# Centering and router product of the expert stage as two half-height matmuls per token tile

## What was changed

Each image's centering becomes a matmul of its own: the stationary operand is the 64 rows of one image of the token tile, the moving operand has 72 columns (64 of the centering matrix, 8 of the router). Image 0 writes into one PSUM bank, image 1 into the other, four tiles of 72 columns in each. The tables for it are laid out anew: `CENR` holds for both halves of the rows the centering matrix and the folded router columns. The square and the logits read the new layout, and write theirs as before.

```diff
@@ norm_parts
-    both = m.W[:, WAT["CEN"][0]:WAT["CRW"][1]]
-    def centered(n=P):
-        return side.cen[:, :].rearrange("p (t f) -> p t f", t=T)[:, :, 0:n]
+    D = C + E
+    def centered(lo, hi):
+        return side.cen[:, :].rearrange("p (h f) -> p h f", h=2)[:, :, 0:T * D].rearrange(
+            "p h (t f) -> p h t f", f=D)[:, :, :, lo:hi]
...
         for t in range(T):
-            mm = nc.tensor.matmul(centered(P + 2 * E)[:, t, :], xst[:, t * P:(t + 1) * P], both, start=True, stop=True)
+            for h in range(2):
+                q = slice(h * C, (h + 1) * C)
+                mm = nc.tensor.matmul(centered(0, D)[:, h, t, :], xst[q, t * P:(t + 1) * P], m.w("CENR")[q, :],
+                                      start=True, stop=True)
         mm.then_inc(s.cen, 1)
...
-        nc.scalar.activation(tiles(side.sq), centered(), ACT.Square).then_inc(s.sq, 1)
+        nc.scalar.activation(side.sq.rearrange("p (t h c) -> p h t c", t=T, h=2), centered(0, C), ACT.Square).then_inc(s.sq, 1)
...
-        routed = side.cen[:, :].rearrange("p (t f) -> p t f", t=T)[:, :, P:P + 2 * E]
-        nc.vector.tensor_tensor(lg.rearrange("p (t h e) -> p t h e", t=T, h=2), routed.rearrange("p t (h e) -> p t h e", h=2),
-                                rstd_of(four, E), ALU.mult).then_inc(s.lg, 1)
+        nc.vector.tensor_tensor(lg.rearrange("p (t h e) -> p h t e", t=T, h=2), centered(C, D),
+                                rstd_of(four, E).rearrange("p t h e -> p h t e"), ALU.mult).then_inc(s.lg, 1)
@@ softmax_context
-            nc.scalar.copy(m.w("CRW"), m.PS[2][:, 256:256 + 2 * E]).then_inc(tb.folded, 1)
+            nc.scalar.copy(m.w("CENR")[:, C:], m.PS[2][:, 256:256 + E]).then_inc(tb.folded, 1)
...
-            nc.tensor.matmul(m.PS[2][:, 256:256 + 2 * E], m.w("CEN"), tb.w("RW"), start=True, stop=True)
+            nc.tensor.matmul(m.PS[2][:, 256:256 + E], m.w("CEN"), tb.w("RW"), start=True, stop=True)
```

More of the change, by code:

```diff
@@ L40 @@
           ("gamma", 1), ("beta", 1), ("one", 1), ("eps6", 1), ("eps5", 1)]
-WREST = [("CEN", P), ("CRW", 2 * E), ("G8", P), ("AVG", P), ("DIF", P), ("WQ0", P), ("WK0", P), ("WV0T", C), ("BV0", C), ("WQ1", P),
+WREST = [("CEN", P), ("CENR", C + E), ("G8", P), ("AVG", P), ("DIF", P), ("WQ0", P), ("WK0", P), ("WV0T", C), ("BV0", C), ("WQ1", P),
          ("WK1", P), ("BK1", P), ("WV1", P), ("BV1", P), ("WR1", P), ("HEAD", C), ("I2", C), ("VT", P), ("WX", P)]
-MCOLS = [("WE", E // 2 * C), ("RW", 2 * E), ("RB", T * 2 * E), ("PRI", T * 2 * E), ("SEL", 2 * (E // 2) * P),
+MCOLS = [("WE", E // 2 * C), ("RW", E), ("RB", T * 2 * E), ("PRI", T * 2 * E), ("SEL", 2 * (E // 2) * P),
          ("EB", P), ("HI1", 1), ("MID1", 1), ("MID2", 1), ("LO2", 1)]
@@ L1630, in layout @@
     half = np.eye(C, dtype=np.float32) / 2
+    cen = (np.eye(C) - 1.0 / C).astype(np.float32)
     wpk = pack(WAT, WN, {
-        "I": eye, "CEN": twice((np.eye(C) - 1.0 / C).astype(np.float32)),
+        "I": eye, "CEN": twice(cen), "CENR": np.concatenate([both(cen), np.zeros((P, E))], axis=1),
         "G8": twice((ch[:, None] // (C // GROUPS) == ch[None] // (C // GROUPS)).astype(np.float32) * (GROUPS / C)),
@@ L1653, in layout @@
     rows = {"HI1": copy == 1, "MID1": copy == 2, "MID2": (copy == 1) & (piece == 2), "LO2": (copy == 1) & (piece < 2)}
-    rw = np.zeros((2, C, 2, E), np.float32)
-    for h in range(2):
-        rw[h, :, h] = i["L0_ffn_router_w"]
     mpk = pack(MAT, MN, {
-        "WE": i["L0_ffn_expert_w"].reshape(E // 2, P, C).transpose(1, 0, 2), "RW": rw.reshape(P, 2 * E),
+        "WE": i["L0_ffn_expert_w"].reshape(E // 2, P, C).transpose(1, 0, 2), "RW": both(i["L0_ffn_router_w"]),
         "RB": np.broadcast_to(i["L0_ffn_router_b"], (P, T * 2, E)),
```

## The program it belongs to

```python
def _ln_t(v, eps=1e-05):
    m = jnp.mean(v, axis=-1, keepdims=True)
    s = jnp.var(v, axis=-1, keepdims=True)
    return (v - m) / jnp.sqrt(s + eps)

def _L0_ffn_ref(x, router_w, router_b, expert_w, expert_b):
    B, N, D, C, E, K = (8, 4096, 64, 64, 8, 2)
    router_probs = jax.nn.softmax(x @ router_w + router_b, axis=-1)
    top_p, top_i = jax.lax.top_k(router_probs, K)
    top_p = top_p / jnp.sum(top_p, axis=-1, keepdims=True)
    expert_out = jnp.einsum('bnd,edc->bnec', x, expert_w) + expert_b
    gathered = jnp.take_along_axis(expert_out, top_i[..., None], axis=2)
    return jnp.einsum('bnk,bnkc->bnc', top_p, gathered)
...
x = x + _L0_conv_ref(_ln_c(x), ...)
t = _to_tokens(x)
t = t + _L0_ffn_ref(_ln_t(t), ...)
```

## The kernel as it stood

| | |
|---|---|
| median of 3 runs | 809.17 us (807.78 to 809.66) |
| profiled execution, its own time | 810.02 us |
| its span in the trace | 808.2 us |
| TensorE busy, whole span | 695.3 us (86%) |
| VectorE busy | 647.4 us (80%) |
| ScalarE busy | 472.6 us (58%) |
| GpSimd busy | 449.7 us (56%) |
| mean granted TensorE clock | 0.942 |

### Its profile

How to read it: one execution, slowest core, us unless ns; L and a number is a source line. 1 busy time by engine, 2 the same in 40 slices (tenths; PEclk the granted TensorE clock), 3 DMA queues, 4 the chain that set the end, 5 groups by cost and what they waited for, 6 DMA issues and landing times. The chain is left out here.

```text
span 808.2 us, 17264 instructions
## 1 busy us (share of the span) xinstructions
PE 695.3 (86%) x4149; PEld 402.8 (50%) x4176; DVE 647.4 (80%) x1898; ACT 472.6 (58%) x1040; POOL 449.7 (56%) x903
## 2 busy tenths in 40 slices
PE   5999997587699999999999886999995999977980
PEld 3666664223544444444344224777773455536860
DVE  4999997699687887878878755777754999978987
ACT  2666664037677777777775222666660465556980
POOL 3555553434477776777767643655540666650570
PEclk9999998599699999999999996999995999998995
DMA  5222210003444544544444202222200544420019
GB/s 178 76 65 77 66 53 1 27 1 115 127 125 129 129 108 130 129 130 122 112 130 104 53 1 91 80 78 78 78 15 25 186 181 179 162 101 1 1 45 372
DMA packets 40672, 78.00 MB, mean 97 GB/s; under 512 B 5424, under 2 KB 5552, under 8 KB 40496
## 3 DMA queue, kind: packets, MB, share of 16 engines
q1 hardware_dynamic: 40624, 77.46, 30.5%
HBM read 18.71 MB, written 16.78 MB: 44 GB/s over the span
## 5 line engine op out<-in xcount | busy, mean ns | idle before, releaser
L312 POOL TENSOR_TENSOR YA<-YA 128x512 f32<-128x512 f32 x96 | 100.1, 1042 | 106.2 <-DVE YA L299 76.6
L1057 DVE TENSOR_TENSOR YA<-PS,YA 128x512 f32<-128x512 f32 x192 | 125.4, 683 | 23.0 <-PE PS L962 16.1
L266 DVE BATCH_NORM_STATS2 YA<-PS 128x6 f32<-128x64 f32 x768 | 109.3, 214 | 35.2 <-PE PS L258 33.8
L982 PE MATMUL PS<-YA 128*64 128x512 f32 x512 | 123.8, 605 | 0.0
L905 ACT ACTIVATE YA<-YA,small 64x256 f32 (+1 forms) x128 | 107.6, 841 | 4.6 <-DVE small L717 1.3
L844 POOL TENSOR_TENSOR YA<-YA 128x512 f32<-128x512 f32 x64 | 81.5, 1277 | 41.2 <-ACT YA L895 41.2
L303 ACT ACTIVATE YA<-YA,W 128x8 f32<-128x8 f32 x96 | 28.5, 297 | 83.3 <-POOL YA L286 83.3
L258 PE MATMUL PS<-W,YA 128*128 128x128 f32 x384 | 62.5, 289 | 16.7 <-DMA YA<-x_dram 7.7
L258 PEld LDWEIGHTS PS<-W,YA 128*128 128x128 f32 x384 | 48.8, 149 | 53.7 <-issue 42.5
L962 PE MATMUL PS<-YA 128*128 128x512 bf16 x171 | 62.6, 388 | 8.5 <-DVE YA L1057 2.9
L895 ACT COPY YA<-PS 128x512 f32<-128x512 f32 x64 | 37.6, 588 | 54.6 <-PE PS L982 52.2
(11 more groups left out here) (191 smaller groups left out, 1561.2 us busy)
## 6 DMA issues: line engine op xcount, KB each, us to landing
YA<-x_dram SPq DMA_DIRECT2D x64, 256.0 KB, 2.8
X<-YA SPq DMA_DIRECT2D x64, 256.0 KB, 2.3
YA<-YA SPq DMA_DIRECT2D x128, 128.0 KB, 2.4
YA<-X SPq DMA_DIRECT2D x32, 256.0 KB, 2.3
x_scratch<-YA SPq DMA_DIRECT2D x32, 256.0 KB, 2.2
out_dram<-X SPq DMA_DIRECT2D x16, 512.0 KB, 4.9
W<-wpk_dram SPq DMA_DIRECT2D x1, 1032.0 KB, 6.9
YA<-mpk_dram SPq DMA_DIRECT2D x1, 778.0 KB, 5.9
```

Of the source, the lines that this page charges most:

```text
L266: ins = nc.vector.bn_stats(side.st[par][:, 6 * g:6 * (g + 1)], side.tok[par][:, g * C:(g + 1) * C])
L312: nc.gpsimd.tensor_tensor(views(side.xT[four]), views(side.xT[four]), groups(side.rstd[par]), ALU.mult).then_inc(s.norm, 1)
L982: mm = nc.tensor.matmul(moP[h * C:(h + 1) * C, :], mw("WE")[:, e * C:(e + 1) * C], xg[2 * e + h], start=False, stop=(e == E // 2 - 1), ski ...
L1057: nc.vector.tensor_tensor(xg[q], gbD[q % 2][:, :], dup[four][q % 2], ALU.mult).then_inc(s.xgd, 1)
```

## A guess before measuring

The prediction took a chain crossing engines in the expert stage, with the centering on it, as the bound. A saving of 0.15 to 0.2 us a chunk over 32 chunks, about 5 us, gave 804.5 us, range 799.5 to 811.

## Timing with the edit

Run time stayed within half a per cent, up by 0.29%.

The changed kernel takes 811.39 us (median of 13 runs, 810.01 to 813.05) against 809.17 us before (median of 13 too): ratio 1.0029, interval 1.0020 to 1.0039. It is slower, by 2.2 us.

A forecast was written before the change was run, and what follows sets the result against it.

The forecast's parts named there:

- Where the path runs: Expert stage: no engine full; after TensorE's centering, VectorE waits 0.35 us for gate 3's broadcast, GpSimd 0.99 for the turned tile.
- Two halves side by side: Centering on TensorE: two row halves of the array were assumed to run side by side, as two column halves do.
- The centering as it was, 1.20 us at 150 ns: Old centering: eight matmuls take 1.20 us a chunk up to the next group's start, 150 ns each at 144 columns.
- A pair of 72 columns in 93 ns: New centering: at 0.8 ns a column a half-height pair takes about 93 ns, eight pairs 0.74 us.
- The 86 ns for a pair of 64 columns: Basis for scaling: 64-column matmuls in two column halves take 43 ns each, so 86 ns a pair.
- The load as a risk: New centering: doubled weight loads of 128 columns may limit narrow pairs and eat part of the gain; 0.75 to 1.0 us expected.
- The share handed on: Of TensorE's 0.2 to 0.45 us gain a chunk, 0.15 to 0.2 us reaches the end through VectorE and GpSimd.
- The other side: Row halves don't run side by side: centering 1.49 us, 0.29 more a chunk, kernel about 818 us; slower had chance 0.17.

## Looking back

### Why the prediction was wrong

**Main cause.** The kernel became 2.2 us slower because two half-height matmuls of 72 columns, side by side, take almost as long as the one full-height matmul of 144 columns that they replace (112 ns against 124 once the group runs), while the change of the array's form around them costs more than that gain. From the first to the last start the centering takes 0.84 us instead of 0.865. The way in, from the broadcast ahead to the first centering matmul, is 0.33 us instead of 0.23, and the way out, from the last centering matmul to the next broadcast, 0.20 instead of 0.115. This comes once a chunk, ahead of a broadcast for which VectorE already waits. With the same sixteen matmuls in two groups, so that the array changes its form twice as often, the kernel took 817.4 us, 6 us more. With full-height matmuls in the same layout the way in was back at 0.23 us. With full-height matmuls of 64 instead of 128 stationary columns it was 0.32 us again. The Trainium skill states this in TensorEngine Tiling, "Key Properties": changing the tiling mode drains TensorE. The trace agrees with such a wait: before, the centering's first weight load starts within 0.01 us of the 512-column matmul ahead of it; in the half-height form it starts 0.32 us after it.

**Where the path runs: right.** The prediction had VectorE waiting for the broadcast of gate 3 behind the centering, and GpSimd for the turned tile. Both waits grew by the whole delay, where they were to shrink: 0.35 to 0.52 us and 0.99 to 1.17 us.

**Two halves side by side: right.** With the loops exchanged, so that neighbouring matmuls share a half, the group took 1.62 us instead of 1.11. The same section of the Trainium skill says that different tiles load and multiply in parallel, and the pairs of the trace, whose two matmuls start 6 to 7 ns apart, agree.

**The centering as it was, 1.20 us at 150 ns: wrong.** The prediction measured from the group's start to the start of the turn's transposes; a gate broadcast of 0.22 us lies between. Eight instructions of 144 columns lie (1.15 - 0.285)/7 = 124 ns apart. Some 0.2 us of the 1.20 never belonged to the centering.

**A pair of 72 columns in 93 ns: wrong, and the step that decided the sign.** It was scaled by streamed columns from matmuls with 64 stationary columns. The loads aren't like that: a float32 instruction with 128 stationary columns comes no closer than about 112 ns to the one before it in the same rows. Full-height matmuls of 72 columns lay 112 ns apart; with 64 stationary columns 66 ns; with 40 instead of 72 streamed columns the half-height pairs stayed at 112 ns. So a pair costs 112 ns, in place of a full-height instruction of 144 columns that costs 124: at best 0.1 us a chunk, where 0.2 to 0.45 was forecast.

**The 86 ns for a pair of 64 columns: misread.** Busy time divided by the count isn't the pace of a short group, though the section on the profile before says so: it spreads the length of the last instruction over the others. Eight such matmuls, four pairs of 222 ns each, in the trace of before:

```profile
101.56 0.40 PE L376 MATMUL PS<-YA 128*64 128x64 f32 x8
```

The pairs come (0.40 - 0.222 - 0.007)/3 = 57 ns apart. The 150 ns of the centering were too long too, so in the forecast gain the two errors offset each other in part; that is luck. Read rightly, 57 and 124 ns and the same scaling would have promised about 64 ns a pair, still further from the 112 measured.

**The load as a risk: named, and too cheap.** The prediction priced the centering at 0.75 to 1.0 us with it. The 0.84 us lies in there, but by chance: it is measured from first to last start and stands against 0.865, not against 1.20. By the prediction's own measure, from the group's start to that of the turn's transposes, the centering went from 1.20 to 307.38 - 306.11 = 1.27 us.

**Entry and exit: missing from the sum.** No term stood for them, and together (0.18 us a chunk) they outweigh the gain inside. With one more wait, 0.055 us before the second pair, they outweigh even the 0.08 us that the closer spacing gives over the group. The trace of before shows such a way in already, where the expert products with 64 stationary columns follow a 512-column broadcast, 302.64 - 302.33 = 0.31 us:

```profile
302.33 0.38 PE L970 MATMUL PS<-YA 128*128 128x512 bf16 x1
...
302.64 1.94 PE L982 MATMUL PS<-YA 128*64 128x512 f32 x8
```

**The share handed on: half of the delay; for a gain it wasn't tested.** The prediction let 0.15 to 0.2 us a chunk reach the end out of a gain of 0.2 to 0.45. Of the measured delay half arrives. Steps come in a short and a long kind (8.14 and 8.78 us before, 8.31 and 8.80 after, by neighbouring starts of the sum that closes a chunk), since GpSimd splits the gates of two chunks once in two steps. In the long step TensorE waits for that split anyway. The weight loads that wait for it, before, after, with the centering in two groups and with full-height matmuls of 72 columns:

```profile
316.61 0.23 PEld L1023 LDWEIGHTS PS<-YA,work 128*128 128x128 bf16 x4 [0.92 <-POOL work L877]
...
300.96 0.23 PEld L1027 LDWEIGHTS PS<-YA,work 128*128 128x128 bf16 x4 [0.77 <-POOL work L881]
...
303.68 0.23 PEld L1030 LDWEIGHTS PS<-YA,work 128*128 128x128 bf16 x4 [0.47 <-POOL work L882]
...
304.32 0.23 PEld L1027 LDWEIGHTS PS<-YA,work 128*128 128x128 bf16 x4 [0.17 <-POOL work L881]
```

The reserve of 0.92 us in a long step soaks up the delay there: 0.77 is left after the change, 0.47 with two groups, 0.17 with full-height matmuls, which add 0.76 us. So a pair of steps pays once for a longer stretch between the broadcasts of gate 2 and gate 3: 0.18 us more there is 0.18 us more for two chunks, and the six kernels tried follow this from 0.14 to 0.75 us. Over the stage the sum comes out: between the first and the last closing sum thirteen short steps are longer, which makes 2.3 us at 0.18 (2.4 measured), and the last five intervals are the same in both kernels to 0.02 us. What the centerings ahead of the first closing sum cost can't be read from one trace.

**The other side.** The prediction's slow case was 818 us, because the halves might not run side by side. That didn't happen; the kernel is slower for another reason.

### What to carry to other kernels

Before splitting a matmul by rows, compare its spacing with the floor of its weight load, not with its stream: here 124 ns stood over a floor of about 112, so two halves at once could win a tenth at best. Count each change between whole-array and part-array matmuls (here 0.1 us in and 0.085 us out) and put the part-array ones in one uninterrupted group. Time a group from its own first to its own last start, and look for other instructions between it and the next row.

### What I had not expected of the hardware

- A float32 instruction with its own load of 128 stationary columns has a floor of about 112 ns, at 128 rows or 64, where no more than 72 columns are streamed: 112 ns apart at 128 rows and 72 streamed columns, and 112 ns a pair of halves at 40 and at 72. With 64 stationary columns it was 66 ns. Two row halves pay the floor at the same time.
- The delay at a change of form doesn't depend on height as such: 0.32 us from the start of a 512-column matmul to the next weight load with 64 rows, 0.32 with 64 columns, and within 0.01 when both use the whole array.
- Where both kinds alternate, sixteen half-height instructions in one group add 0.18 us to the time between the broadcasts of gate 2 and gate 3, in two groups 0.48.
